# Graph layers on one core: high-part products ahead of the wait for the low part, a semaphore for each piece of split weights, and the splitting copy three gelus later

### What is the reference?

```python
# first layer
h = x @ W.T + b;  scores = (h @ attn) @ h.T, masked by adj
x = layernorm(x + elu(softmax(scores) @ h))
# three graph layers
for l in range(3):
    scores = leaky(si[:, :, None] + sj[:, None, :] + attn_b[l]), masked by adj
    agg = softmax(scores) @ x
    h = layernorm(x + agg) * g1[l] + beta1[l]
    ff = gelu(h @ W1[l] + b1[l]) @ W2[l] + b2[l]
    x = layernorm(h + ff) * g2[l] + beta2[l]
x = layernorm(x_before + x)
```

### Which lines change?

In `aggregate` and in `down` the eight products with the high part as the stationary operand stand ahead of the wait for the low part, behind a wait for the high part; the four with the low part follow. Each of the eight pieces of split weights has its own semaphore, and `up` waits for the piece it reads. ScalarE's copy of the raw piece stands behind gelu 4 and not behind gelu 1; VectorE takes its low part in the next turn, ahead of the low part of h; SyncE stores it there, and the next raw load and two mask loads are arranged around that store.

```diff
-    L.s_split_in = sem("split_in")
+    L.s_split_in = [sem(f"split_in{f}") for f in range(w1.shape[2] // P)]
...
-            sp.dma_start(L.w[f][:, :, :].bitcast(F32), split[layer, f]).then_inc(L.s_split_in, 16)
+            sp.dma_start(L.w[f][:, :, :].bitcast(F32), split[layer, f]).then_inc(L.s_split_in[f], 16)
...
+                for r in tops[:1]:
+                    load_mask(r + MASKS)
+                for f in split_at(k - 1):
+                    store_split(layer_of(k - 1) + 1, f)
+                for r in tops[1:2]:
+                    load_mask(r + MASKS)
                 for f in split_at(k):
                     load_raw(layer_of(k) + 1, f)
-                for r in tops[:2]:
-                    load_mask(r + MASKS)
...
-                for f in split_at(k):
-                    store_split(layer_of(k) + 1, f)
...
-                    if f == 1 and k < K:
+                    if f == 4 and k < K:
                         for i in split_at(k):
                             raw_hi(layer_of(k) + 1, i)
...
+                for i in split_at(k - 1):
+                    raw_lo(layer_of(k - 1) + 1, i)
                 if ffn:
                     h_lo(k - 1)
...
-                    if f == 3 and agg:
-                        for i in split_at(k):
-                            raw_lo(layer_of(k) + 1, i)
...
+                pe.wait_ge(L.s_exp, 2 * n + 1)
+                for t in range(TC):
+                    hi = L.pT[0][:, n % P_RING, t * P:(t + 1) * P]
+                    pe.matmul(L.A[:, t, 0:DE], hi, L.x_hi[par][:, j, :], start=(j == 0), stop=False)
+                    pe.matmul(L.A[:, t, 0:D], hi, L.x_lo[par][:, j, :], start=False, stop=False)
                 pe.wait_ge(L.s_lo, n + 1)
                 for t in range(TC):
-                    ts = slice(t * P, (t + 1) * P)
-                    hi, lo = L.pT[0][:, n % P_RING, ts], L.pT[1][:, n % P_RING, ts]
-                    pe.matmul(L.A[:, t, 0:DE], hi, L.x_hi[par][:, j, :], start=(j == 0), stop=False)
-                    pe.matmul(L.A[:, t, 0:DE], lo, L.x_hi[par][:, j, :], start=False, stop=False)
-                    mm = pe.matmul(L.A[:, t, 0:D], hi, L.x_lo[par][:, j, :], start=False, stop=(j == NT - 1))
+                    lo = L.pT[1][:, n % P_RING, t * P:(t + 1) * P]
+                    mm = pe.matmul(L.A[:, t, 0:DE], lo, L.x_hi[par][:, j, :], start=False, stop=(j == NT - 1))
...
-            if new_layer(m) and f == 0:
-                pe.wait_ge(L.s_split_in, 16 * KF * (layer_of(m) + 1))
+            if new_layer(m):
+                pe.wait_ge(L.s_split_in[f], 16 * (layer_of(m) + 1))
...
-            pe.wait_ge(L.s_g_lo, n + 1)
             last = f == KF - 1
+            pe.wait_ge(L.s_gelu, 2 * (n + 1))
             for t in range(TC):
-                ts = slice(t * P, (t + 1) * P)
-                hi, lo = L.g_hi[:, n % G_RING, ts], L.g_lo[:, n % G_RING, ts]
+                hi = L.g_hi[:, n % G_RING, t * P:(t + 1) * P]
                 pe.matmul(L.Y[:, t, :], hi, w2_part(0, f), start=False, stop=False)
                 pe.matmul(L.Y[:, t, :], hi, w2_part(1, f), start=False, stop=False)
+            pe.wait_ge(L.s_g_lo, n + 1)
+            for t in range(TC):
+                lo = L.g_lo[:, n % G_RING, t * P:(t + 1) * P]
                 mm = pe.matmul(L.Y[:, t, :], lo, w2_part(0, f), start=False, stop=last and t % 2 == 1)
```

### Where does the old version spend its time?

One profiled execution on the slowest core, in us unless ns is written; L12 is line 12 of the kernel. 1 busy time (PEld: TensorE's weight loads), 2 busy tenths in 40 slices (PEclk: granted clock), 3 DMA queues, 4 the chain that ended last, 5 costly groups with the idle time before them and its releaser, 6 DMA issues.

```text
span 2339.6 us, 44738 instructions
## 1 busy us (share of the span) xinstructions
PE 2266.7 (97%) x15900; PEld 2100.0 (90%) x15900; DVE 2081.9 (89%) x4844; ACT 1678.3 (72%) x2682; POOL 1101.6 (47%) x1319
## 2 busy tenths in 40 slices
PE   8999999997899999999999999999999999999997
PEld 7988888896899999899999999999998999999996
DVE  5998999999798989989999999999898999999875
ACT  3444444334788888788888888988888878788784
POOL 3556666565253443443434345344344564653521
PEclk9999999999999999999999999999999999999998
DMA  5665555466979777787575665765666657566431
GB/s 164 183 197 168 154 158 169 134 185 204 235 204 233 213 208 195 216 221 207 172 248 158 186 205 172 205 184 171 183 194 217 176 159 216 163 190 179 122 106 46
DMA packets 282815, 427.00 MB, mean 183 GB/s; under 512 B 89376, under 2 KB 183264, under 8 KB 282592
## 3 DMA queue, kind: packets, MB, share of 16 engines
q1 hardware_dynamic: 254944, 323.47, 44.5%
q0 software_dynamic: 27648, 100.68, 18.7%
HBM read 226.65 MB, written 79.99 MB: 131 GB/s over the span
## 4 chain that ended last, share of the span: by engine, by line
PE 57%; DVE 17%; ACT 9%; POOL 6%; DMA 5%; issue 4%; SPq 1%; DVEq 0%; ACTq 0%; POOLq 0%
PE A L1928 6%; PE A L1929 5%; PE A L1930 5%; PE PT L1959 4%; PE PT L1955 4%; PE PT L1956 4%; DVE t L1600 4%; PE Y L1969 3%; PE Y L1970 3%; PE Y L1971 3%; DVE g_lo L1689 2%; PE A L45 2%; PE A L46 2%; PE A L47 2%; ACT t L1461 2%
## 5 line engine op out<-in xcount | busy, mean ns | idle before, releaser
L1928 PE MATMUL A<-x_hi,pT_hi 128*128 128x258 f32 x1536 | 439.8, 286 | 7.5 <-DVE u L1619 4.3
L1969 PE MATMUL Y<-w,g_hi 128*128 128x256 f32 x1536 | 438.0, 285 | 6.6 <-DVE g_lo L1689 5.5
L1929 PE MATMUL A<-x_hi,pT_lo 128*128 128x258 f32 x1536 | 434.1, 283 | 0.0
L1930 PE MATMUL A<-x_lo,pT_hi 128*128 128x256 f32 x1536 | 431.9, 281 | 0.0
L1970 PE MATMUL Y<-w,g_hi 128*128 128x256 f32 x1536 | 430.6, 280 | 0.0
L1971 PE MATMUL Y<-w,g_lo 128*128 128x256 f32 x1536 | 430.1, 280 | 0.0
L1507 ACT ACTIVATE g<-PT,b 128x512 f32<-128x512 f32 x384 | 263.8, 687 | 219.6 <-PE PT L1959 215.8
L1363 POOL DMA_DIRECT2D t<-maskT x192 | 173.4, 946 | 399.4 <-DVE t L1600 392.6
L1607 DVE TENSOR_TENSOR pT_lo<-t,pT_hi 128x512 fp32r<-128x512 f32 x384 | 256.8, 684 | 80.5 <-ACT t L1461 80.0
L1689 DVE TENSOR_TENSOR g_lo<-g,g_hi 128x512 fp32r<-128x512 f32 x384 | 262.9, 685 | 66.3 <-ACT g_hi L1510 66.1
L1969 PEld LDWEIGHTS Y<-w,g_hi 128*128 128x128 f32 x1536 | 289.3, 188 | 28.3 <-DVE g_lo L1689 11.9
(11 more groups left out here) (196 smaller groups left out, 5791.9 us busy)
## 6 DMA issues: line engine op xcount, KB each, us to landing
t<-maskT POOLq DMA_DIRECT2D x192, 512.0 KB, 4.6
mask<-mask SPq DMA_DIRECT2D x192, 256.0 KB, 4.4
a_adj_t<-in_adj SPq DMA_DIRECT2D x64, 512.0 KB, 4.4
maskT<-turned SPq DMA_DIRECT2D x64, 512.0 KB, 5.0
rrow<-rline SPq DMA_DIRECT2D x96, 256.0 KB, 4.9
x_rows<-rows SPq DMA_DIRECT2D x24, 1024.0 KB, 7.7
mask<-a_mask SPq DMA_DIRECT2D x64, 256.0 KB, 4.6
turned<-maskT SPq DMA_DIRECT2D x32, 512.0 KB, 6.9
```

Source lines behind the costliest of these rows:

```text
L1928: pe.matmul(L.A[:, t, 0:DE], hi, L.x_hi[par][:, j, :], start=(j == 0), stop=False)
L1929: pe.matmul(L.A[:, t, 0:DE], lo, L.x_hi[par][:, j, :], start=False, stop=False)
L1930: mm = pe.matmul(L.A[:, t, 0:D], hi, L.x_lo[par][:, j, :], start=False, stop=(j == NT - 1))
L1969: pe.matmul(L.Y[:, t, :], hi, w2_part(0, f), start=False, stop=False)
```

### How fast was the old version?

| | |
|---|---|
| time, median of 3 runs | 2346.72 us (2340.11 to 2352.82) |
| profiled execution, its own time | 2341.39 us |
| its span | 2339.6 us |
| granted TensorE clock, mean | 0.993 |
| PE busy | 2266.7 us (97%) |
| PEld busy | 2100.0 us (90%) |
| DVE busy | 2081.9 us (89%) |
| ACT busy | 1678.3 us (72%) |
| POOL busy | 1101.6 us (47%) |
| DMA moved | 427.00 MB, mean 183 GB/s |

### Did it help?

The kernel now needs 0.98% less time.

The changed kernel took 2319.89 us (median of 4 runs, 2319.45 to 2325.57) beside 2343.91 us for the kernel before (4 runs, 2340.11 to 2352.82): a ratio of 0.9902, 95% interval 0.9877 to 0.9928, or some 23 us of 2344. The profiled execution took 2325.57 us, its span is 2323.7 us.

The account below looks back on a forecast made before the run. The prediction took TensorE to set the pace, with 1585 us of matmul work in 1600. Its terms, 10 + 3 + 4 = 17 us, were cut to 14, giving 2333 us, range 2320 to 2345.

Parts of the forecast that it names:

- the third term of the sum: ScalarE's copy behind gelu 1: its 14.6 us in four waits for raw weights would mostly close, 4 us net.
- the first term: TensorE's weight loads in aggregation and down: high-part products ahead cover most of 18.3 us waits for low parts, gaining 10 us.
- new costs: Splitting turns: raw load leaves some 3 us later; 0.69 us low part may delay h's low part 16 times; 3 us.
- The feared other outcome: Store, landing, load chain makes raw weights late in 16 turns, ScalarE idling 2 us more each: 2360 us; slower side 0.07.
- The second term: TensorE's one wait for all eight pieces of split weights, 3.0 us once, goes with a semaphore for each piece.
- The cut for waits that only move: Whole sum: 17 us cut to 14, as closed idle time partly reappears as waits, VectorE being busy 1443 of 1600 us.

### Why was the prediction right in direction and too small?

**The outcome and its main cause.** The forecast was 2333 us, range 2320 to 2345, 0.55 for faster by over 0.5%. The median was 2319.89 us, just under the range; the ratio of 0.9902 on the 2346.72 us of then gives 2323.7 us, inside it. The gain was 23 us where 14 us were forecast. The kernel became 1% faster, and the main cause of its lost time and of the gain is the splitting of the next layer's weights, which held up the feed-forward in 16 of 48 turns: these turns hold 13 of the 20 us by which the turns became shorter in the traces. With the new splitting schedule alone the kernel took 2335.26 us beside 2346.44 us, ratio 0.9945 (0.9924 to 0.9967), or 13 us, and all 16 turns fell to some 35.6 us. The products of the high part put first gave 9 us alone (ratio 0.9961, 0.9936 to 0.9986), the semaphores for each piece nothing that the times resolve (0.9993).

The intervals of the first two overlap, so which is larger is read from the traces, one execution of each. Of the 13 us in the splitting turns the schedule alone removes all, and the high parts first alone remove 8 of the same 13. With the schedule alone taken out of the changed kernel, 8 us came back in these turns; the times say 12 us, give or take 8. By the ratios the three parts alone sum to 1.0%, as the whole does. By the traces they share 8 us, so that sum is one only within the noise.

**The step that failed: the third term of the sum, the splitting copy.** The prediction saw ScalarE stand 14.6 us for raw weights, at a copy behind the second gelu of a turn, and counted on 4 us net: about half of the wait, as the gaps overlap those of the first term, less 3 us for new costs, a load that leaves later and a low part ahead of the low part of h. The schedule gave 13 us alone, and 8 us in the splitting turns where the high parts were first already. Neither new cost came. The load did leave later, by 6 us of its turn in turn 8 and not 3, as SyncE held it until the store before had landed, and there were eight waits, 9.0 us in all; but the longest was 1.9 us, and they fell where ScalarE has slack, so that the splitting turns took 35.55 to 35.62 us, like all others of the first two layers. An operation of 0.7 us ahead of the low part of h showed in no turn. The feared other outcome, 2360 us from raw weights that are late in all 16 turns, did not come either: they were late in eight, and it cost nothing that a turn shows.

**What the term left out.** The weights' low part itself, 0.7 us of VectorE between two slices, delayed the low parts of gelu. In turns 20 to 27, where no raw load was late, the splitting cost 0.25 to 0.5 us a turn, 2.6 us in all; with ScalarE's copy and VectorE's low part only moved to later slices of the same turn, every splitting turn took some 36.0 us instead of 35.6 us although ScalarE's wait was gone. So of some 13 us in the traces (10.4 in turns 4 to 11, 2.6 in turns 20 to 27) 7 to 8 are ScalarE's wait (turns 4 to 11 fell by 7.0 us with that move, and before the change the four of them with such a wait took 8.2 us more than the other four), and the rest goes only when the low part leaves the slices as well. Whether the store in the next turn has a share of that rest wasn't tried apart from the low part.

**The first term was sized well when it stands alone, for partly other reasons.** 10 us were expected from putting the products of the high part first, out of 18.3 us of waits ahead of weight loads; alone it gave 9 us. Some 4 us of it are in turns 33 to 47, which have no splitting: with the down product alone reordered they stayed at 534.33 us, with the aggregation too they took 530.12 us. The rest is in the splitting turns, where it hides the same lateness that the new schedule removes: 5.5 us in turns 4 to 11 (0.8 us of it because the waits for raw weights were shorter in that execution) and 2.6 us in turns 20 to 27. There each wait for raw weights cost the turn its length less 1.3 to 1.4 us with the old order of products and less 2.2 us with the high parts first, in the down product alone as in both. Beside the new schedule, what the traces leave to this term is the 4 us: the prediction gave the overlap of the two terms to the first, and the runs show that either of them takes it.

**The second term held in the trace.** 3.0 us were to go with the one wait for all pieces; turn 32 went from 38.92 to 35.61 us. But that turn differs between executions (35.68 us in one without the edit), so the mean gain may be smaller, and the time of the edit alone cannot be told from none.

**The cut for waits that only move was not needed.** 17 us were cut to 14 since VectorE is busy 90% of the stretch from 700 to 2300 us. The turns became shorter by 20 us in the traces, more than the uncut sum. A turn of the first two layers takes 35.6 us in the changed kernel, and TensorE's matmuls cover 200.00 us of each 200 us from 700 to 1700 us; VectorE was busy 90% of the stretch before and 91% after. In the third layer most turns still take 36.0 us, and what holds them stays open.

### What carries over to other kernels?

Side work (here the preparation of the next layer's weights) belongs where its engines have slack, and both halves of it count: a load that may be late costs nothing at a place where the engine would wait for TensorE anyway, and the same 0.7 us operation that is free ahead of one product costs 0.4 us a turn ahead of another (the low part of the weights, ahead of the low part of h and ahead of a low part of gelu). A wait off the engine that sets the pace costs what is left of it after the slack: here a wait of ScalarE less 1.3 us, or less 2.2 us once eight more products stood ahead of the operand that came late. When an engine that sets the pace shows 97% busy, measure its turns: the excess of single turns over the common one sizes each part of a change better than the sum of the waits that the profile names. And two edits that remove the same lateness overlap, so they are measured both alone and taken out of the whole.

### What did the runs show that was not expected?

Single profiled executions of these kernels differ most in one place. The first three turns took between 106.84 and 114.02 us in the eight profiled executions, whatever the edit, while turns 12 to 19 took 284.51 to 285.27 us in all of them. In a long case, the kernel with the down product alone reordered, the waits from 600 to 660 us were:

```profile
DVE pT_lo L1607 <- ACT t L1461: 13.1, 6, 5.9
ACT pT_hi L1460 <- DMA t<-maskT: 6.2, 1, 6.2
...
PE A L1928 <- DVE pT_lo L1607: 4.7, 1, 4.7
```

One late transfer of a transposed mask held ScalarE for 6.2 us, then VectorE, then TensorE for 4.7 us. Then TensorE's clock was low: from 651 to 654.5 us, right behind that wait, the granted clock was 0.52 of full speed, close to the lower of its two levels (1.2 beside 2.4 GHz), and products started 0.21 us apart instead of 0.12 us:

```profile
651.00:654.50 3.50, 2.79 (x13) 2.79 (x14) 3.16 (x5) 3.50 (x6) 1.46 (x4) 0.52 0.95 259
```

The turn took 41.80 us instead of 35.6 us: 4.7 us of wait and some 1.5 us of slower products. The changed kernel with the old splitting schedule shows the same in that turn, a wait of 4.5 us, a clock of 0.54 in that stretch and 41.79 us. The clock goes with the times of whole executions too. In 33 executions of the kernel before, its mean was 0.989 to 0.995: the five at 0.994 or above took 2341 us in the mean, the six at 0.990 or below 2356 us. How much of these 15 us is the clock and how much the waits ahead of it the runs do not separate.

The spread of the first turns is as large as the smaller parts of the change, and is why their single profiled executions are read by stretches and not by their spans.
